# Constant products in TensorE's waits around the changes of stage, and the next batch's context projected as the last product of an attention step

**Profile.** The page is one execution under the profiler, slowest core; times in us unless marked ns, Lnnn a source line. Parts: engine busy times, 40 slices in busy tenths (PEclk is TensorE's granted clock), DMA queues, the critical chain, the costliest instruction groups (busy, mean ns, idle before and its releaser), DMA issues. The chain is left out here.

```text
span 707.1 us, 12785 instructions
## 1 busy us (share of the span) xinstructions
PE 595.0 (84%) x3746; PEld 472.4 (67%) x3746; DVE 519.0 (73%) x1167; ACT 361.6 (51%) x862; POOL 370.8 (52%) x721
## 2 busy tenths in 40 slices
PE   0688989897599899966888878876799999999993
PEld 0466666664467678744666666654799999999972
DVE  2556788785389878856678877774998988787774
ACT  0255776663467667732565666654114445344452
POOL 2345677774144423455456767522805666665663
PEclk9999999999799999985699898997999999999998
DMA  3263333331000000003563223220000000000000
GB/s 94 65 178 82 71 70 68 64 65 31 0 1 0 1 1 1 1 8 83 149 175 69 61 61 65 54 47 14 1 1 1 9 8 2 8 8 9 2 8 16
DMA packets 47332, 29.20 MB, mean 41 GB/s; under 512 B 6288, under 2 KB 46240, under 8 KB 46752
## 3 DMA queue, kind: packets, MB, share of 16 engines
q1 hardware_dynamic: 47264, 28.39, 16.9%
HBM read 10.54 MB, written 1.05 MB: 16 GB/s over the span
## 5 line engine op out<-in xcount | busy, mean ns | idle before, releaser
L1379 DVE SCALAR_TENSOR_TENSOR qkv<-bank,ex,qkv 128x384 f32<-128x384 f32 x240 | 135.2, 612 | 26.6 <-PE bank L1060 24.9
L1352 POOL TENSOR_TENSOR x_res<-x_res,scaled 128x128 f32<-128x128 f32 x192 | 88.9, 463 | 66.0 <-ACT scaled L1463 51.5
L1463 ACT ACTIVATE scaled<-bank,w_over_den 128x128 f32<-128x128 f32 x224 | 63.4, 375 | 71.8 <-PE bank L1060 71.8
L1058 PE MATMUL bank<-proj_qkv_high,tT_high 128*128 128x384 f32 x256 | 90.2, 352 | 5.8 <-DVE qkv L1379 3.5
L475 DVE TENSOR_REDUCE negm<-bank 128x4 f32<-128x512 f32 x128 | 82.4, 682 | 14.6 <-PE bank L559 14.2
L412 ACT ACTIVATE pt<-bank 128x512 f32<-128x512 f32 x128 | 69.8, 599 | 34.9 <-PE bank L566 34.5
L1060 PE MATMUL bank<-proj_qkv_high,tT_low 128*128 128x384 f32 x256 | 87.3, 341 | 0.0
L1059 PE MATMUL bank<-proj_qkv_low,tT_high 128*128 128x384 f32 x256 | 87.0, 340 | 0.0
L1082 POOL TENSOR_TENSOR z_low<-hw,z_high 128x512 fp32r<-128x512 f32 x32 | 41.4, 1294 | 75.8 <-ACT z_high L1150 75.8
L566 PE MATMUL bank<-q2exp,kd 128*128 128x512 f32 x128 | 56.0, 491 | 16.3 <-ACT pt L412 10.0
L559 PE MATMUL bank<-kexp,q 128*128 128x512 f32 x128 | 65.9, 571 | 3.9 <-DMA kexp<-kd 2.7
(11 more groups left out here) (214 smaller groups left out, 1411.7 us busy)
## 6 DMA issues: line engine op xcount, KB each, us to landing
kexp<-kd SPq DMA_DIRECT2D x128, 64.0 KB, 2.0
q2exp<-q SPq DMA_DIRECT2D x128, 64.0 KB, 2.0
proj_qkv<-in_proj_qkv SPq DMA_DIRECT2D x4, 768.0 KB, 4.7
ctxc<-in_ctxT SPq DMA_DIRECT2D x32, 64.0 KB, 2.1
ew<-in_ew SPq DMA_DIRECT2D x2, 1024.0 KB
x_res<-in_x SPq DMA_DIRECT2D x1, 1024.0 KB, 4.9
proj_o<-in_proj_o SPq DMA_DIRECT2D x1, 1024.0 KB, 5.3
out_y<-x_res SPq DMA_DIRECT2D x8, 128.0 KB, 1.9
```

Source lines behind the costliest of these rows:

```text
L1058: pe.matmul(out, xh, wh, start=True, stop=False)
L1352: pool.tensor_tensor(into, start, part[:, c, :], ALU.add).then_inc(sidechain_r, 1)
L1379: dve.scalar_tensor_tensor(acc, bank, gate, acc, ALU.mult, ALU.add).then_inc(sum_r, 1)
L1463: mm = act.activation(k.scaled[n % 2][:, c, :], tile(out_bank(UNITS * p + u), c), ACT.Identity, scale=k.wo16[:, p % 2, t, e:e + 1])
```

**Old kernel.**

| what | value |
|---|---|
| median of 3 runs | 709.52 us |
| the profiled execution, its own time | 708.84 us |
| span of the profile | 707.1 us |
| TensorE busy (PE) | 595.0 us, 84% |
| VectorE busy (DVE) | 519.0 us, 73% |
| GpSimd busy (POOL) | 370.8 us, 52% |
| ScalarE busy (ACT) | 361.6 us, 51% |
| granted TensorE clock, mean | 0.935 |
| attention 0, from its first product | 13.0 to 181 us |
| experts 0 | 183 to 311 us |
| attention 1 | 313 to 489 us |
| experts 1 | 490 us to the end |

**Computes.**

```python
x = x + L0_xattn(layernorm(x), ctx, ctx)   # q = xn@WQ.T, k, v = ctx@WK.T, ctx@WV.T; causal; softmax; @WO.T + bO
x = x + L0_ffn(layernorm(x))               # 8 experts, top 2: w = softmax(top2(router(t)));
                                           # y = t + sum_e w[:,e] * (silu(t@ew1[e] + eb1[e]) @ ew2[e] + eb2[e])
x = x + L1_xattn(layernorm(x), ctx, ctx)   # as L0, not causal, with biases; q and k rotated twice (rope)
x = x + L1_ffn(layernorm(x))               # 16 experts: q, k, v = sum_e w[:,e] * (x @ proj[e]);
                                           # o = softmax(q@k.T/sqrt(h)) @ v over the tokens of a batch; then
                                           # out = sum_e w[:,e] * (o @ o_proj[e])
```

**Change tried.** A helper `keep_clock` issues a number of equal products of two constant bfloat16 tiles (128x128 and 128x512) into a bank that holds nothing at the time; nobody reads them. They are put into attention 1's first step (6, 2, 3 and 10 products) and before the first scores of its second step (8), into the last two steps of both attentions (8, 3 and 3), behind the last step (8), behind the last turn of weights in attention 0 (8), and around the last transposes of experts 0 (3 and 8). Besides, the context product of a batch is issued as the last product of the step before, the transpose of the input moves behind the products of probabilities and v, and ScalarE copies k and v without waiting for that transpose.

```diff
--- before.py
+++ after.py
@@ -254,6 +254,12 @@
         k.hs, k.yT = [sb(f"hs{m}", [128, GW]) for m in range(4)], sb("yT", [128, GW])
 
 
+def keep_clock(pe, k, bank, count):
+
+    for _ in range(count):
+        pe.matmul(bank[:], k.identb[:], k.mask_qk[:], start=True, stop=True)
+
+
 def attention(nc, k, a, n):
 
 
@@ -415,11 +421,11 @@
                 par, p, pp, s, t = m % 2, b + 1, 1 - m % 2, b - 1, b - 2
                 if isin(p):
                     act.wait_ge(kv_r, p + 1)
-                    act.wait_ge(xt_r, p + 1)
                     if not early(p):
                         act.wait_ge(kpad_r, 2 * (p - 1))
                         act.wait_ge(vaug_r, p - 1)
                     act.activation(k.kvraw[:, pp, :], IN[:, 0:256], ACT.Copy).then_inc(kvc_r, 1)
+                    act.wait_ge(xt_r, p + 1)
                     if not early(p):
                         act.wait_ge(q_r, p - 1)
                     act.activation(k.xnT[:, pp, :], IN[:, 384:512], ACT.Copy).then_inc(xtc_r, 1)
@@ -546,6 +552,22 @@
 
         @block.tensor
         def _(pe):
+            def project_context(b, par):
+
+                pe.wait_ge(ctx_in[par], 8 * (b - par) + 16)
+                if b:
+                    pe.wait_ge(qc_r, b)
+                after(pe, res_r, b - 3)
+                pe.matmul(IN[:, 0:256], k.ctxc[:, par, :], k.wkv[n][:], start=True, stop=True).then_inc(kv_r, 1)
+
+            def idle(b, before, after_last):
+
+                if b < 0 and n == 1 and before:
+                    keep_clock(pe, k, SC[0], before)
+                if b >= B and after_last:
+                    pe.wait_ge(max_r, QUADS * B)
+                    keep_clock(pe, k, SC[0], after_last)
+
             def step(b, m):
                 par, p, pp, s, t = m % 2, b + 1, 1 - m % 2, b - 1, b - 2
 
@@ -565,16 +587,6 @@
                             pe.wait_ge(exp_r, QUADS * s + q - 1)
                         pe.matmul(ST[q % 2][:], k.kd[(m - 1) % KD][:, q, :], k.q2exp[pp][:, q, :, :], start=True,
                                   stop=True).then_inc(st_r, 1)
-                if isin(p):
-
-                    pe.wait_ge(ctx_in[pp], 8 * (p - pp) + 16)
-                    if not early(p, 1):
-                        pe.wait_ge(qc_r, p)
-                    if not early(t, 1):
-                        pe.wait_ge(res_r, t)
-                    pe.matmul(IN[:, 0:256], k.ctxc[:, pp, :], k.wkv[n][:], start=True, stop=True).then_inc(kv_r, 1)
-                    pe.wait_ge(xn_r, p + 1)
-                    pe.transpose(IN[:, 384:512], k.xn[:, pp, :], k.ident[:]).then_inc(xt_r, 1)
                 if isin(t):
                     pe.wait_ge(vaug_r, t + 1)
                     if not early(t, 1):
@@ -586,16 +598,26 @@
                             mm = pe.matmul(PV[SLOTS * j:SLOTS * (j + 1), q * S:q * S + S],
                                            k.vaug[par][:, PER * q + j, :], k.pt[q][:, j, :], start=True, stop=True)
                         mm.then_inc(pv_r, 1)
+                if isin(p):
+                    idle(b, 6, 0)
+                    pe.wait_ge(kvc_r, p + 1)
+                    pe.wait_ge(xn_r, p + 1)
+                    pe.transpose(IN[:, 384:512], k.xn[:, pp, :], k.ident[:]).then_inc(xt_r, 1)
                 if isin(b):
+                    if b == 0 and n == 1:
+                        keep_clock(pe, k, SC[0], 8)
                     pe.wait_ge(kexp_r[par], 32 * (b - par) + 64)
                     pe.wait_ge(q1_r, b + 1)
                     pass1((0, 1))
                 if isin(p):
+                    idle(b, 2, 0)
                     pe.wait_ge(kvc_r, p + 1)
                     pe.wait_ge(xtc_r, p + 1)
                     pe.matmul(IN[:, 256:384], k.xnT[:, pp, :], k.wq[n][:], start=True, stop=True).then_inc(q_r, 1)
                 if isin(t):
 
+                    if b > B:
+                        idle(b, 0, 3)
                     pe.wait_ge(pvc_r, t + 1)
                     for q in range(QUADS):
                         mm = pe.transpose(PV[:, q * S:q * S + S], k.pve[:, par, q * S:q * S + S], k.ident[:])
@@ -605,6 +627,7 @@
                         pe.wait_ge(q1_r, b + 1)
                     route_pe(pe, r, i, stage)
                 if isin(p):
+                    idle(b, 3, 0)
                     pe.wait_ge(kpad_r, 2 * (p + 1))
                     if isin(s):
                         pe.wait_ge(q2_r, s + 1)
@@ -612,9 +635,12 @@
                 if isin(b):
                     pass1((2, 3))
                 if isin(s):
+                    idle(b, 0, 8)
                     pe.wait_ge(q2exp_r[pp], 32 * (s - pp) + 64)
                     pass2((0, 1))
                 if isin(t):
+                    if b > B:
+                        idle(b, 0, 3)
                     pe.wait_ge(on_r, t + 1)
                     if isin(p):
                         pe.wait_ge(qc_r, p + 1)
@@ -634,15 +660,21 @@
                         pe.wait_ge(q2_r, s + 1)
                     turn(pe, TK, k.qpad[par], k.identr, q2tr_r)
                 if isin(p):
+                    idle(b, 10, 0)
                     pe.wait_ge(qpad_r, 2 * (p + 1))
                     if isin(b):
                         pe.wait_ge(q1_r, b + 1)
                     for i, stage in routed(b):
                         slot_read(pe, r, i, stage)
                     turn(pe, TQ, k.qpad[pp], k.identr, qtr_r)
+                if isin(p + 1):
+                    project_context(p + 1, par)
+            project_context(0, 0)
             steps(pe, step)
+            idle(B, 0, 8)
             if n == 0:
                 route_pe(pe, r, 0, ROWS)
+                idle(B, 0, 8)
 
 
 def turn(pe, bank, pad, identr, done):
@@ -1230,7 +1262,10 @@
                         pe.matmul(r.LG[:, 0:E1], k.ones[:], k.sq[:], start=True, stop=True).then_inc(n2_r, 1)
             for u in range(G * N - LAG0, G * N):
                 down(u)
+            pe.wait_ge(silu_r, G * N)
+            keep_clock(pe, k, U[0], 3)
             turn_y(G - 1)
+            keep_clock(pe, k, U[0], 8)
 
 
 OQ, RINGB, PT = 4, 4, 2
```

**Outcome.** Faster: a run takes 1.0% less time than it did.

The changed kernel takes 701.27 us (median of four runs, lowest 699.71 us), beside 708.4 us for the kernel before on the same chip. The ratio is 0.9896, 95% interval 0.987 to 0.9923: 7.1 us or 1.0% faster. One of the four runs was disturbed and took 2289 us; the ratio leaves it out. The profiled execution took 701.71 us, its span is 699.9 us.

A forecast was written before the change was run, and what follows sets the result against it. The prediction held that TensorE matters at the changes of stage, where its clock has fallen, and that latencies bound the second attention's start. Its terms: 3.5 + 2 - 2 + 2 + 1 = 6.5 us gained, 703 us, range 695 to 711.

The forecast's parts named there:

- Each product costs 0.23 us at the high level and 0.46 us at the low one: Price of one added 512-column product, at the changes of stage: estimated 0.23 us at 2.4 GHz, 0.46 us at 1.2 GHz.
- Experts 0 starts at the high clock: 3.5 us with the slow tail before it: First expert layer: streaming at its start shrinks by 2.5 us, the tail before it by 1 us, if the clock holds.
- Experts 1 gives 2 us, because VectorE's sums cap it: Second expert layer's start: the held clock gains 2 us, capped by VectorE's sums.
- The products behind each stage's last useful one hold the barriers: minus 2 us: Three stage ends: eight products behind the last useful one delay each end by up to 1 us, minus 2 us together.
- Attention 1's start gives 2 us net: Second attention's start: ten products before q's turn cost 1 to 3 us, recovered clock returns 3 to 4: 2 us gained.
- The new order gives 1 us over 32 steps: Attention steps: transpose behind the probability products, k and v copied earlier, q later; 1 us gained over 32 steps.
- The way to slower: Low-level products delay the second attention's start and stage ends, later transpose costs 0.2 us per step: about 714 us; slower 0.14.

**Why the prediction was right, and where its terms were off.**

The forecast was 703 us, a gain of 6.5 us; measured were 701.27 us, a gain of 7.1 us or 1.04% (0.77% to 1.3%). The main cause is the one it named. **The constant products stream columns while TensorE would be idle, so its clock stays at 2.4 GHz over the changes of stage.** With the same products cut from 512 to 16 columns, all instructions and waits kept, the kernel took 0.9954 of the time before (0.9915 to 0.9993), and with no products 0.9961; with the full products and the old order of work it took 0.9871 (0.9799 to 0.9943). These intervals overlap somewhat, the clocks don't: the mean granted clock was 0.952 to 0.966 in seven executions with all the full products, in either order, and 0.903 to 0.935 in 47 without full products.

Of the 7.2 us between the two profiles, the changes of stage (the starts of both expert layers and the barriers) give 3.8 us net, attention 1 gives 5.3 us and the setup 0.5 us; attention 0 takes 1.7 us back and the rest of experts 0 0.7 us. So the larger part lies in attention 1, for which the forecast had 2 us.

- *Each product costs 0.23 us at the high level and 0.46 us at the low one* (an estimate from durations of another product of 512 columns, 0.40 and 0.63 us). Close: eight in a row lasted 1.89 us, the last of them 0.38 us, so they are (1.89 - 0.38)/7 = 0.22 us apart, and ten took 2.33 us. At the low level six took 2.77 us, the last of them 0.65 us: (2.77 - 0.65)/5 = 0.42 us. The Trainium skill's page "TensorE: Matmul & The Clock Gate" (section "Wait — 56ns, not 53.3ns?") gives 426.7 ns from start to start for products of 512 columns back to back while the array is cold, and 215.7 ns once it is warm. The traces agree with it: 0.42 us and 0.22 us.
- *Experts 0 starts at the high clock: 3.5 us with the slow tail before it.* The start gave 2.40 us (18.27 to 15.87 us), and the last two steps of attention 0, the slow tail, gave 0.49 us where 1 us was forecast. The term was 0.6 us too large.
- *Experts 1 gives 2 us, because VectorE's sums cap it.* This term was mis-sized: the stage shrank by 3.17 us, 212.22 to 209.05 us. The sums did come close to being the bound (VectorE busy 3.67 of 4.00 us at the start, 1.85 us before), but that capped less than was taken off: the first sum of the second pair of batches came 21.40 us after the stage's first sum, 24.49 us before, so 3.09 us were won by then and kept.
- *The products behind each stage's last useful one hold the barriers: minus 2 us.* 1.76 us were measured (0.65, 0.83, 0.28). The forecast did not say that they also carry the clock over the barrier. Without them the three barriers were 2.24 us shorter than in the changed kernel, the clock fell in or just behind them, the start of experts 0 was 1.6 us and that of experts 1 2.9 us longer: a net loss of 2.3 us by the profiles. In the time it could not be told (0.988 against 0.9896).
- *Attention 1's start gives 2 us net: ten products before the turn of q cost 1 to 3 us, the recovered clock returns 3 to 4 us.* The middle of these figures is 1.5 us, not 2. The cost is the step that failed. The clock had not fallen there (1.00 at 319 to 323 us): the products behind experts 0 carried it over the barrier and those of the start held it. So the ten took 2.33 us and fitted the wait: q was ready at 323.39 us and its turn began at 323.44 us. With the old order of work they held it by 0.4 us. The return fits: the stretch to the first residual shrank by 3.27 us, from 37.55 to 34.28 us. In the three kernels with full products there it took 34.28 to 36.35 us, in the five without 36.64 to 37.55 us. With these 29 products taken out of the changed kernel it grew by 2.4 us, but the kernel took 0.9878 of the time before, no more than with them (0.9896): its steps behind the first residual happened to take 3.2 us less, and the intervals are wider than 2 us. So no gain in time is shown for the start's products.
- *The last steps of attention 1* had no term, and the products stand there too. Its last two steps took 13.26 us before, 13.29 us with no products and 13.05 us with narrow ones, and 11.80 to 11.90 us in all five kernels with full products: 1.4 to 1.5 us gained. With the start's 3.3 us that is 4.7 of attention 1's 5.3 us. The 0.6 us left is less than the scatter of the steps between (118.3 to 122.6 us).
- *The new order gives 1 us over 32 steps.* Alone it gave 0.39% (0.04% to 0.74%), some 3 us, an interval that holds the forecast 1 us as well. Beside the products nothing of it can be seen: 0.9871 without the new order, 0.9896 with it. It adds a wait of its own, too, in steps that have no probability products to hide it: the transpose of the input now waits 0.5 us for ScalarE's copy of k and v, four times, 1.9 us in all.
- *The way to slower (products at the low level that only delay) did not come about at the ends of the stages, since the clock had not yet fallen there.* It was nearest in attention 1's first step with the products behind each stage's last useful one taken out: the clock had fallen over the barrier, and the six products before the transpose of the input ran 0.42 us apart.

That the total came within 0.6 us of the forecast is partly luck: experts 1 gave 1.2 us more than its term and the tail and start of experts 0 0.6 us less, and the forecast had no term for attention 1's last steps nor for the clock's falls inside the stages. Attention 0 took 163.8 to 169.8 us in eight profiles of programs that differ little there. In the longest of them three steps took 1.6 to 1.9 us more than in the kernel before, each with a fall of the granted clock.

**What to carry to other kernels.**

Where the profile shows TensorE streaming without a gap at granted clock 0.50 behind a barrier or a wait, price the products at the high level from rows of the same kernel: that difference (here 2.4 and 3.1 us for two starts of a stage) is what a few idle-time products before it can return. Put them in waits that they fit, and count what they hold open behind the last useful instruction. Test it with the same instructions cut to a few columns, which tells the clock from the order of work; and don't credit one stretch of one profile when the falls of the clock elsewhere are worth as much.

**What the runs showed of the hardware.**

The granted clock does not tell the level at the very start. The window from 20 to 30 us of the kernel before reads 1.00, yet its 512-column products last what they last at 0.50 elsewhere:

```profile
25.76 0.65 PE L557 MATMUL bank<-mask_qk,identb 128*128 128x512 bf16 x1
```

From 46 us the same product takes 0.39 us. So the mean granted clock leaves out low-clock time at the start of every kernel here. The Trainium skill's page "TensorE: Matmul & The Clock Gate" (Part 1) says that "the default state is throttled, and activity releases the throttle"; by the durations the trace agrees, by the clock's column it would not.

The clock can fall while TensorE is streaming. With the products behind each stage's last useful one taken out, TensorE was idle for 2.0 us over the barrier to experts 0, streamed for 1.2 us at the high level, and then fell (0.40, 0.42, 0.62 us for three products in a row). And it can stay down long: in the kernel before it was at 0.50 from about 315 to 347 us. Up to 342 us TensorE's work there was broken by waits (17.5 us busy from 315 to 342 us), from then on it had no gap, and then the clock rose.
